# A gated block kernel: the first threshold search started at the magnitudes, remainders placed behind its rounds, and the third bias split moved to the up stage

## The edit

The first search no longer waits for three remainders: the low part of the gates now stands behind its round 0, that of the shared weights behind round 1. ScalarE's work between the gate units is reordered to fit, and the second copy of the gates' high part is taken from the first one, later. The biases b3 are loaded once the shared products are done, their copies follow the up weights' on ScalarE, and their low part stands on VectorE between the first masks and the second search. The fourth shared product stands one tile earlier on VectorE, and the first up product is moved from behind the check of the cut to the third tile of the pass over the largest.

```diff
@@ -228,7 +228,7 @@
         yk = [xg, xgT]
         o_sb = y_sb
 
-        names = """const_ready x_loaded0 x_loaded1 x_loaded2 rw_loaded router_loaded gate_w_loaded0 gate_w_loaded1 gate_w_loaded2
+        names = """const_ready x_loaded0 x_loaded1 x_loaded2 rw_loaded router_loaded gate_w_loaded0 gate_w_loaded1 gate_w_loaded2 b3_loaded
             up_w_loaded0 up_w_loaded1 up_w_loaded2 shared_loaded down_w_loaded0 down_w_loaded1 down_w_loaded2 down_w_loaded3
             ln_var ln_root xn_ready xn_stored xnT_psum xnT_high_ready xnT_split w_high_ready w_split
             sw12_high_ready sw12_split wd_high_ready wd_split
@@ -302,8 +302,6 @@
             sp.dma_start(sw12_raw[:], shared_w12.rearrange("(k p) n -> p k n", p=P)).then_inc(S["shared_loaded"], 16)
             sp.dma_start(sw3[:], shared_w3.rearrange("(k p) n -> p k n", p=P)).then_inc(S["shared_loaded"], 16)
             sp.dma_start(sb12[:], shared_b12).then_inc(S["shared_loaded"], 16)
-            sp.dma_start(b3_all[0:E, :], expert_b3).then_inc(S["shared_loaded"], 16)
-            sp.dma_start(b3_all[E:E + 1, :], shared_b3).then_inc(S["shared_loaded"], 16)
 
             sp.wait_ge(S["y_zero"], 1)
             sp.dma_start(slot_y[FULL * P:SLOTS, :].rearrange("(j p) n -> p j n", p=P),
@@ -352,7 +350,9 @@
                 sp.dma_start(proj(w_raw)[:, :, a:b], w_up_t[:, a:b].rearrange("(k p) n -> p k n", p=P)
                              ).then_inc(up_w_loaded[c], 16)
             n_extra = extra(sp)
-            sp.wait_ge(S["shared_psum"], 4 * SC)
+            sp.wait_ge(S["shT_ready"], 2 * SC)
+            sp.dma_start(b3_all[0:E, :], expert_b3).then_inc(S["b3_loaded"], 16)
+            sp.dma_start(b3_all[E:E + 1, :], shared_b3).then_inc(S["b3_loaded"], 16)
             there = [load_w12(b, b) for b in range(2)]
             for b in range(2):
                 load_w3(b, b)
@@ -583,28 +583,25 @@
             nc.scalar.activation(ex_t, tmp_t[:], ACT.Exp).then_inc(S["exp_out"], 1)
             while unit[0] < tile_done(HALF - 1):
                 silu_gate()
-            act.wait_ge(S["shared_loaded"], 16 * 5)
+            silu_gate()
+            count_tiles(0, 0)
+            act.wait_ge(S["gateT_psum"], 1)
+            for q in range(2):
+                nc.scalar.activation(gateT[STACKED[0], q * BANK:(q + 1) * BANK], bank[6 + q][0:E + 1, :], ACT.Copy
+                                     ).then_inc(S["gateT_high_ready"], 1)
+            for n in range(2):
+                silu_gate()
+            count_tiles(0, 1)
+            act.wait_ge(S["shared_loaded"], 16 * 3)
             act.wait_ge(S["xn_ready"], NT)
             nc.scalar.activation(sw12_high[:], sw12_raw[:], ACT.Copy).then_inc(S["sw12_high_ready"], 1)
-
-            act.wait_ge(S["const_ready"], 11)
-            for n in (0, 2):
-                nc.scalar.activation(b3_stack[STACKED[n], :], b3_all, ACT.Copy).then_inc(S["b3_high_ready"], 1)
-            act.wait_ge(S["gateT_psum"], 1)
             for n in range(2):
-                for q in range(2):
-                    nc.scalar.activation(gateT[STACKED[n], q * BANK:(q + 1) * BANK], bank[6 + q][0:E + 1, :], ACT.Copy
-                                         ).then_inc(S["gateT_high_ready"], 1)
-
-            for n, units in enumerate((3, 4, 6)):
-                while unit[0] < tile_done(HALF - 1) + units:
-                    silu_gate()
-                count_tiles(0, n)
+                silu_gate()
+            count_tiles(0, 2)
             while unit[0] < NT * NP_:
                 silu_gate()
 
             act.wait_ge(S["y_zeroed"], 16)
-            act.wait_ge(S["b3_split"], 1)
             act.wait_ge(S["tile_b12_psum"], 1)
             nc.scalar.activation(tile_b12[:], bank[7][:, 0:2 * LISTED].rearrange("p (m j) -> p m j", m=2), ACT.Copy
                                  ).then_inc(S["tile_b12_ready"], 1)
@@ -623,6 +620,12 @@
                     high_piece(proj(w_raw), u)
 
 
+            act.wait_ge(S["const_ready"], 11)
+            nc.scalar.activation(gateT[STACKED[1], :], gateT[STACKED[0], :].bitcast(F32), ACT.Copy
+                                 ).then_inc(S["gateT_high_ready"], 1)
+            act.wait_ge(S["b3_loaded"], 32)
+            for n in (0, 2):
+                nc.scalar.activation(b3_stack[STACKED[n], :], b3_all, ACT.Copy).then_inc(S["b3_high_ready"], 1)
             for i in range(HALF):
                 act.wait_ge(S["s_masked"], i + 1)
                 magnitude(1, i)
@@ -839,16 +842,18 @@
             V.tensor_scalar(one_tile[:], te_f[0:E, :], -1.0, part_f[0:E, :], ALU.add, ALU.is_equal
                             ).then_inc(S["one_tile_ready"], 1)
 
-            dve.wait_ge(S["gateT_psum"], 1)
-            dve.wait_ge(S["gateT_high_ready"], 4)
-            for q in range(2):
-                cols = slice(q * BANK, (q + 1) * BANK)
-                ins = V.tensor_tensor(gateT[STACKED[2], cols], bank[6 + q][0:E + 1, :], gateT[STACKED[0], cols].bitcast(F32),
-                                      ALU.subtract)
-            ins.then_inc(S["gateT_ready"], 1)
-            dve.wait_ge(S["b3_high_ready"], 2)
-            V.tensor_tensor(b3_stack[STACKED[1], :], b3_all, b3_stack[STACKED[0], :].bitcast(F32), ALU.subtract
-                            ).then_inc(S["b3_split"], 1)
+            def gateT_low():
+                dve.wait_ge(S["gateT_psum"], 1)
+                dve.wait_ge(S["gateT_high_ready"], 2)
+                for q in range(2):
+                    cols = slice(q * BANK, (q + 1) * BANK)
+                    V.tensor_tensor(gateT[STACKED[2], cols], bank[6 + q][0:E + 1, :], gateT[STACKED[0], cols].bitcast(F32),
+                                    ALU.subtract).then_inc(S["gateT_ready"], 1)
+
+            def b3_low():
+                dve.wait_ge(S["b3_high_ready"], 2)
+                V.tensor_tensor(b3_stack[STACKED[1], :], b3_all, b3_stack[STACKED[0], :].bitcast(F32), ALU.subtract
+                                ).then_inc(S["b3_split"], 1)
 
 
 
@@ -997,8 +1002,6 @@
                 V.tensor_tensor(proj(w_low)[:, :, a:b], proj(w_raw)[:, :, a:b], proj(w_high)[:, :, a:b].bitcast(F32),
                                 ALU.subtract).then_inc(S["w_split"], 1)
 
-            dve.wait_ge(S["sw12_high_ready"], 1)
-            V.tensor_tensor(sw12_low[:], sw12_raw[:], sw12_high[:].bitcast(F32), ALU.subtract).then_inc(S["sw12_split"], 1)
             search_start(0)
             for n in range(ROUNDS):
                 for i in range(BY_DVE[0]):
@@ -1006,15 +1009,22 @@
                 if n >= 3:
                     mul_shared(n - 3)
                 narrow(0, n)
+                if n == 0:
+                    gateT_low()
+                if n == 1:
+                    dve.wait_ge(S["sw12_high_ready"], 1)
+                    V.tensor_tensor(sw12_low[:], sw12_raw[:], sw12_high[:].bitcast(F32), ALU.subtract
+                                    ).then_inc(S["sw12_split"], 1)
             for i in range(HALF):
                 if i < NP_:
                     low_up(i)
                 largest_counted(0, i)
-                if i in (0, 2):
-                    mul_shared(2 + i // 2)
+                if i < 2:
+                    mul_shared(2 + i)
+                elif i == 2:
+                    multiply_up(0)
             exact_threshold(0)
             check_cut(0)
-            multiply_up(0)
             general_search(0)
             dve.wait_ge(S["su_ready"], NP_)
             for i in range(HALF):
@@ -1022,6 +1032,7 @@
                 if i == 1:
                     dve.wait_ge(S["s_masked"], 2)
                     multiply_up(1)
+            b3_low()
             dve.wait_ge(S["s_masked"], HALF)
             search_start(1)
             for n in range(ROUNDS):
@@ -1176,7 +1187,7 @@
 
 
             pe.wait_ge(S["sw12_split"], 1)
-            pe.wait_ge(S["gateT_ready"], 1)
+            pe.wait_ge(S["gateT_ready"], 2)
             pe.wait_ge(S["b12_loaded"], 16)
             pe.wait_ge(S["one_tile_ready"], 1)
             for m in range(2):
@@ -1301,6 +1312,7 @@
                                    down(w_high)[0:b - a, k, :], down(w_low)[0:b - a, k, :], k == 0, k == IC - 1)
                 ins.then_inc(S["down_psum"], 1)
                 if t == 0:
+                    pe.wait_ge(S["gateT_high_ready"], 3)
                     pe.wait_ge(S["b3_split"], 1)
                     pe.wait_ge(S["z_split"], 2)
                     pe.wait_ge(S["y_ready"], n_extra * 2 + FULL)
```

## The computation

```python
def attn(x, w_gate, w_up, w_down):
    s = silu(einsum('bsh,ih->bsi', x, w_gate))
    _, idx = top_k(-abs(s), 688)              # per token: the 688 smallest magnitudes
    s = s.at[rows, idx].set(0.0)
    s = s * einsum('bsh,ih->bsi', x, w_up)
    return einsum('bsi,hi->bsh', s, w_down)

def ffn(xt):
    scores = softmax(xt @ router_w + router_b) + router_bias
    # the best 2 of 4 groups of experts, of them the best 2 experts: gate [T, 16]
    y = sum over e: gate[:, e] * ((silu(xt @ w1[e] + b1[e]) * (xt @ w2[e] + b2[e])) @ w3[e] + b3[e])
    z = silu(xt @ sw1 + sb1) * (xt @ sw2 + sb2) @ sw3 + sb3
    return y + z

xn = layernorm(x)
out = x + attn(xn) * silu(ffn(xn))
```

## The kernel as it stood

| | before |
|---|---|
| median of three executions | 326.11 us |
| profiled execution, its own time | 327.09 us |
| profiled execution, span | 325.3 us |
| TensorE busy | 296.2 us (91%) |
| VectorE busy | 208.5 us (64%) |
| ScalarE busy | 131.5 us (40%) |
| GpSimd busy | 80.9 us (25%) |
| mean granted TensorE clock | 0.973 |

### One profiled run, no edit

One profiled execution on the slowest core, in us unless ns is written; L12 is line 12 of the kernel. 1 busy time (PEld: TensorE's weight loads), 2 busy tenths in 40 slices (PEclk: granted clock), 3 DMA queues, 4 the chain that ended last, 5 costly groups with the idle time before them and its releaser, 6 DMA issues.

```text
span 325.3 us, 4354 instructions
## 1 busy us (share of the span) xinstructions
PE 296.2 (91%) x1480; PEld 246.3 (76%) x1480; DVE 208.5 (64%) x446; ACT 131.5 (40%) x211; POOL 80.9 (25%) x82
## 2 busy tenths in 40 slices
PE   0899999997999999889999879699799999999995
PEld 0899888885788788668887658588588888888883
DVE  4962488499999998799999933302836545523531
ACT  2485734946792004634413337345452122120200
POOL 5537000487100200000006331224715321022000
PEclk9999999998999999979999997899979999999999
DMA  7939930000720610000004997855645541323100
GB/s 231 373 129 322 404 130 2 1 0 2 275 75 0 218 43 1 0 2 0 0 2 130 325 326 256 308 165 184 200 152 180 193 129 70 126 65 129 66 32 32
DMA packets 22055, 42.95 MB, mean 132 GB/s; under 512 B 3185, under 2 KB 5281, under 8 KB 22034
## 3 DMA queue, kind: packets, MB, share of 16 engines
q1 hardware_dynamic: 18898, 34.25, 30.3%
q0 software_dynamic: 3136, 8.43, 8.6%
HBM read 30.07 MB, written 12.61 MB: 131 GB/s over the span
## 4 chain that ended last, share of the span: by engine, by line
PE 57%; DVE 26%; DMA 8%; issue 3%; ACT 3%; SPq 2%; DVEq 0%
PE bank L1124 14%; PE bank L1126 14%; PE bank L1125 14%; DMA w<-expert_w 7%; DVE work L869 6%; PE bank L1224 5%; PE bank L1233 3%; DVE top L909 3%; PE bank L1268 3%; DVE work L908 3%; DVE s L991 2%; DVE w_low L997 2%; DVE s L972 2%; DMA s<-x 1%; PE bank L1134 1%
## 5 line engine op out<-in xcount | busy, mean ns | idle before, releaser
L1124 PE MATMUL bank<-w_high,xnT_high 128*128 128x512 f32 (+2 forms) x192 | 73.4, 382 | 6.1 <-DVE s L991 2.6
L1126 PE MATMUL bank<-w_high,xnT_low 128*128 128x512 f32 (+2 forms) x192 | 72.8, 379 | 0.0
L1125 PE MATMUL bank<-w_low,xnT_high 128*128 128x512 f32 (+2 forms) x192 | 72.8, 379 | 0.0
L1124 PEld LDWEIGHTS bank<-w_high,xnT_high 128*128 128x128 f32 x192 | 36.9, 192 | 13.5 <-DVE s L991 2.9
L1224 PEld LDWEIGHTS bank<-xgT,w 128*128 128x128 f32 x256 | 33.7, 208 | 11.1 <-issue 8.9
L1125 PEld LDWEIGHTS bank<-w_low,xnT_high 128*128 128x128 f32 x192 | 37.0, 193 | 5.8
L1126 PEld LDWEIGHTS bank<-w_high,xnT_low 128*128 128x128 f32 x192 | 36.9, 192 | 5.7
L542 ACT ACTIVATE act_junk<-mag_rows,cur 128x1376 bf16<-128x1376 f32 x20 | 28.9, 1443 | 24.1 <-DVE cur L902 14.5
L1224 PE MATMUL bank<-xgT,w 128*128 128x128 f32 x256 | 34.3, 293 | 3.5 <-DMA w<-expert_w 3.1
L1124 PE MATMUL bank<-w_high,sdT_high 128*128 128x512 f32 (+1 forms) x88 | 35.3, 401 | 0.0
L1126 PE MATMUL bank<-w_high,sdT_low 128*128 128x512 f32 (+1 forms) x88 | 34.8, 396 | 0.0
(11 more groups left out here) (203 smaller groups left out, 477.9 us busy)
## 6 DMA issues: line engine op xcount, KB each, us to landing
slot_y<-y_sb SPq DMA_DIRECT2D x1, 4096.0 KB, 16.7
w<-expert_w SPq DMA_DIRECT2D x16, 256.0 KB, 3.6
slot_y<-y_sb SPq DMA_DIRECT2D x16, 256.0 KB, 2.3
w<-expert_w SPq DMA_DIRECT2D x6, 512.0 KB, 4.2
s<-w_gate_t SPq DMA_DIRECT2D x2, 1024.0 KB, 11.1
xn_rows<-mag_rows SPq DMA_DIRECT2D x1, 2048.0 KB, 8.6
w_raw<-w_up_t SPq DMA_DIRECT2D x2, 1024.0 KB, 6.9
w_raw<-w_down_t SPq DMA_DIRECT2D x2, 1024.0 KB, 6.3
```

Source lines behind the costliest of these rows:

```text
L1124: TE.matmul(dst, stat_high, mov_high, start=first, stop=False)
L1125: TE.matmul(dst, stat_high, mov_low, start=False, stop=False)
L1126: return TE.matmul(dst, stat_low, mov_high, start=False, stop=last)
```

## Expected

It took VectorE's chain with the first search, which holds TensorE back at the fifth up tile, as the bound: 5.1 - 1.1 - 0.7 = 3.3 us, less 0.4, so 326.1 - 2.9 = 323.2 us, range 320.6 to 325.8 us.

## On the chip

Run time went down by 1.1%.

Over 20 executions each, the kernel after the change took 323.51 us in the median (320.37 to 327.99) and the kernel before 326.88 us (323.12 to 330.43). The ratio after/before is 0.9894, with a 95% interval of 0.9865 to 0.9923: 3.5 us less (0.0106 x 326.88), within 2%, and clear of no change. The predicted 323.2 us lies 0.3 us from the median. (In both kernels some executions are a little longer at a lower TensorE clock; the ratios here leave them out, the medians do not.)

What follows compares the result with a forecast made beforehand.

Steps and rivals of the forecast that it cites:

- The prediction's first term: VectorE ahead of the first search: 4.38 us of waiting for ScalarE's gates' copies plus 0.68 us of b3, 5.1 us saved.
- What is given back: VectorE up to the fifth up tile: 1.1 us, 0.7 us and 0.4 us taken off the 5.1 us, leaving 2.9 us.
- ScalarE's fuller order: ScalarE's reordered work: 0.4 us taken off VectorE's gain.
- the uncovered sum of the check: GpSimd's sum of the check: with the 1.71 us up product moved ahead, about 0.7 us of it is left open.
- The wait of round 3: First search, round 3: VectorE waits about 1.1 us, as ScalarE counts only after the first shared product has left TensorE.
- The waits of TensorE: Before the fifth up tile: waits of 2.3 and 1.1 us go, but TensorE waits longer there; not added to VectorE's gain.
- The strongest way to a slower end: TensorE idles 4 to 5 us before the fifth tile, then runs longer at 1.2 GHz; weight loads no earlier; 328 us.

Runs made afterwards that it cites:

- the eight kernels: The kernels before and after the change and six follow-up kernels, each edited from one of these two; ratios to the kernel before from 0.9864 to 0.9998.

## Afterwards

### Why the prediction was right

**The main cause.** The kernel became 3.5 us faster (ratio 0.9894, interval 0.9865 to 0.9923) because VectorE, which searches the thresholds and then has to multiply the up products out of PSUM, no longer stands 4.38 us idle for ScalarE's copies ahead of the search, and so frees the banks of the fifth up tile 3.47 us earlier, counted from the end of the router's work. TensorE is busy 91% of the time, but at this tile it waits for VectorE. With VectorE given three idle passes ahead of the second search, which put the fifth tile 4.23 us later, the ratio was 0.9998 (0.9952 to 1.0044): no gain is left by it, though the medians over all executions (325.54 against 327.22 us for the kernel before) leave 1.7 us. With TensorE given 2.8 us of work it doesn't need in the fourth tile, the fifth tile started no later and the gain stayed (0.9904, 0.9840 to 0.9969).

**Point by point.** The prediction's first term, VectorE's wait of 4.38 us plus the 0.68 us of the b3 part moved into a later wait, was 5.1 us. Measured at the first count of the search, the lead was 5.36 us: that count starts 1.03 us behind the router's end in place of 9.96 us, less 1.28 and 2.29 us of low parts that come later. The b3 part did fall into the wait for the second magnitudes, which shrank from 1.61 to 0.90 us.

What is given back was predicted as 1.1 us in round 3, 0.4 us for ScalarE's fuller order and 0.7 us for the uncovered sum of the check. Rounds 0, 1 and 3 took 0.27, 0.07 and 0.94 us longer than before, 1.28 us together against 1.5. The wait of round 3 was not quite the one named: the prediction had VectorE wait for ScalarE's counts, and 0.79 us of it was VectorE's wait for the first shared product itself, which TensorE had not yet made. The uncovered sum cost 0.67 us: with the first up product and the fourth shared product put back in their old places the lead rose from 3.47 to 4.14 us. So the sum, 5.36 - 1.28 - 0.67 = 3.4 us, came out half a microsecond above the predicted 2.9: the first term was 0.3 us too small, and what is given back in the rounds 0.2 us too large.

**Where luck helped.** The predicted 323.2 us is closer to the median (323.51 us) than the gain is to its forecast. The prediction subtracted 2.9 us from 326.1 us, the median of three executions, and over 20 the kernel before took 326.88 us; the gain was 3.4 us by the medians and 3.5 us by the ratio, and the two differences, 0.8 and 0.5 us, partly cancel.

**What did not add.** The waits of TensorE for the SiLU (2.3 us) and for the fourth shared product (1.1 us) vanished and bought nothing, as predicted: the wait before the fifth tile grew from 2.6 to 4.6 us. TensorE reached that tile 5.5 us earlier, counted from the router's end: the 3.4 us of these waits, and some 2 us of clock and smaller gaps (between 80 and 85 us its granted clock was 0.73 before and 1.00 after). None of it could be used ahead of VectorE's lead of 3.47 us. The sum of these two, 3.4 us, equals the gain by accident: with TensorE given 2.8 us of extra work the fifth tile started no later and the ratio stayed (0.9904), so they are not the cause.

**What the prediction did not see.** It treated the change as one package. It has three parts, and their gains overlap. The early start of the search alone gave a lead of 3.63 us (ratio 0.9898, 0.9845 to 0.9951), the late b3 and gates' copies alone 2.91 us (0.9936, 0.9895 to 0.9978), and both together, without the moved products, 4.14 us (0.9864, 0.9796 to 0.9931), since both attack the same wait of 4.38 us. There is a floor besides: with the early start VectorE waits 0.8 us in round 3 for TensorE's first shared product, so what VectorE saves ahead of it no longer counts. That product came 0.50 us later with the early start alone than with both parts, which is all but the whole difference of their leads (4.14 and 3.63 us). The moved products take 0.67 us of the lead back. What the early start alone leaves to the rest of the change is -0.16 us of lead: it carries the change by itself. By time alone these kernels can't be ranked, as their intervals overlap. The leads, each from one execution, can: the kernel after the change and the same with extra work for TensorE, whose VectorE program is the same, both gave 3.47 us.

**What the range had to hold.** The time behind the fifth tile isn't fixed. The prediction let the stages behind start earlier by the whole lead and otherwise stay as they were. But the stretch from the fifth tile to the first expert product took 31.46 to 33.74 us in the eight kernels in which it is the same work, and the expert stage itself 62.85 us before, 59.38 after and 59.1 to 65.8 in all eight. The 5.5 us between the two profiled spans are therefore not the effect of the change; the effect is the ratio over 20 executions. An earlier start of the expert stage may not arrive in full either: the three kernels that began it earliest (108.2 to 108.9 us behind the router's end, against 111.1 for the kernel after the change) waited 7.9 to 8.7 us in it for expert weights, against 6.4 us, and took 61.7 to 65.8 us for it. But the kernel before began it at 113.9 us and waited 8.1 us, so this is not shown. How much of the lead the end of the kernel gets is therefore told only by the ratios, and that the gain (3.5 us) equals the lead (3.47 us) is in part chance. The strongest way to a slower end (328 us) that the prediction named was a longer stretch at 1.2 GHz behind the longer wait, together with weight loads that are met no earlier. The first was in part there, as the last section shows, but it cost 0.7 us and did not turn the sign; the second does not show, with waits for weights of 8.1 us before and 6.4 us after.

### What to carry to other kernels

Where an engine's program order puts small conversions ahead of a long serial chain, start the chain as soon as its own input is there and put the conversions into its rounds; then moving the conversions of the other engine away as well brings little more (0.5 us of lead here), so try the parts one at a time. A wait that goes from an engine which waits again later for the chain buys nothing: the gain is the chain's lead at the last place where it is waited for. Before a product is moved up to shorten one wait, see whether it covers another one, as here a sum on a third engine (0.67 us).

### What the runs showed of the hardware

The granted clock fell in the stretch behind TensorE's wait before the fifth up tile, and not by the wait's length alone. The windows of the kernel after the change (columns: us, TensorE busy and its products, granted clock, DMA share, GB/s), with a wait of 4.6 us:

```profile
130.00:135.00 5.00, 2.27 (x14) 1.00 0.00 0
135.00:140.00 5.00, 3.12 (x7) 0.50 0.02 3
140.00:145.00 5.00, 5.00 (x20) 0.82 0.00 0
145.00:150.00 5.00, 5.00 (x27) 1.00 0.00 0
```

The kernel before, with a wait of 2.6 us, has a dip as well (first block). The change with its two moved products put back in their old places has the same wait of 2.6 us and no dip (second block):

```profile
135.00:140.00 5.00, 2.37 (x15) 1.00 0.00 0
140.00:145.00 5.00, 5.00 (x16) 0.66 0.01 3
```

```profile
135.00:140.00 5.00, 3.21 (x14) 1.00 0.01 3
140.00:145.00 5.00, 5.00 (x27) 1.00 0.00 0
```

At a granted clock of 0.50, the level of 1.2 GHz, products of 512 columns start 0.43 us apart, against 0.23 us at the full 2.4 GHz. With the dip the way from the fifth tile to the first expert product was 1.6 us longer after a wait of 2.6 us (33.04 against 31.47 us) and 2.2 us longer after one of 4.6 us (33.71 us), so that of the 3.47 us of lead 2.80 us were left at the first expert product in this pair of executions. The Trainium skill, "TensorE: Matmul & The Clock Gate", section "What's actually happening", says that "the default state is throttled, and activity releases the throttle"; the traces agree: where the clock fell, it fell with the wait, and it was back at 1.00 once the products ran again (145 to 150 us in the windows of the kernel after the change).

ScalarE's copies of 17 partitions cost as much as wide ones: two gates' copies of 17 x 512 out of PSUM took 1.05 us, and two SiLUs of 128 x 512, out of PSUM too, 1.09 us. Two b3 copies of 17 x 512 took 1.27 us, 0.63 each, and the gates' copy of 17 x 1024 took 1.06 us (all with the early start alone). The Trainium skill, "ScalarE: Activation LUTs", section "What ACT_TABLE_LOAD costs", gives 186 ns + 0.833 ns per element of a row for an activation with immediate scale and bias, by which, as an estimate, a row of 512 takes 0.61 us and one of 1,024 takes 1.04 us; the last three copies agree to some 0.02 us each. By these rows the moved copies cost 1.27 + 1.06 = 2.3 us of ScalarE. With them alone moved away, VectorE's wait fell from 4.38 to 1.99 us, by 2.4 us.
